# q2 turned by one DMA per tile in place of eight TensorE transposes and a VectorE evacuation

## What was changed

One DMA per tile, issued by SyncE, writes q2 transposed from SBUF to SBUF; TensorE's transposes of q2 and VectorE's copy are gone. q2T keeps the 1536, so VectorE once sums w2T over its eight chunks and multiplies by -1536 (`offset`), and a matmul of ones with that row block is added to each product. w2T and q2T are f16. The four tiles have four q2T buffers, the products alternate between two PSUM banks, and SyncE's loop is unrolled: the load of group n+3, the four transposing DMAs of group n, the stores of group n.

```diff
@@ sync
-            with sp.Fori(2, NG - 1) as n:
-                load(n + 1)
-                store(n - 2)
-            for n in range(NG - 3, NG):
+            def turn_q2(n, t):
+                if t < QUANT_V:
+                    sp.wait_ge(s_q2, n * QUANT_V + t + 1)
+                else:
+                    sp.wait_ge(s_q2g, n * (GT - QUANT_V) + t - QUANT_V + 1)
+                if not (isinstance(n, int) and n == 0):
+                    sp.wait_ge(s_o, (n - 1) * GT + t + 1)
+                sp.dma_start_transpose(out=q2T[:, t, :, :], in_=q2[:, t, :]).then_inc(ld_q2T[t], 16)
...
+            for n in range(NG):
+                if n + 3 < NG:
+                    load(n + 3)
+                for t in range(GT):
+                    turn_q2(n, t)
                 store(n)
@@ tensor
-            def turn_q2(n, t):
...
-                for k in range(FC):
-                    last = pe.transpose(ps[:, k, :], q2[:, t, k * P:(k + 1) * P], ident16[:, :])
-                last.then_inc(s_q2t, 1)
             def result(n, t):
-                pe.wait_ge(s_q2T, n * GT + t + 1)
-                if t and shared2(n):
-                    pe.wait_ge(s_out, n * GT + t)
-                _, buf, ps = place2(n, t)
+                pe.wait_ge(ld_q2T[t], 16 * (n + 1))
+                if isinstance(n, int) and n == 0 and t == 0:
+                    pe.wait_ge(s_corr, 1)
+                if shared2(n) and t >= 2:
+                    pe.wait_ge(s_out, n * GT + t - 1)
+                ps = place2(n, t)
+                pe.matmul(ps, ones16[:, :], corr[:, :], start=True, stop=False)
                 for k in range(FC):
-                    last = pe.matmul(ps, q2T[:, buf, k, :], w2T[:, k, :], start=(k == 0), stop=(k == FC - 1))
+                    last = pe.matmul(ps, q2T[:, t, k, :], w2T[:, k, :], start=False, stop=(k == FC - 1))
                 last.then_inc(s_o, 1)
@@ tensor, step
                     for t in range(2, GT):
                         turn_probs(n, t)
-                if tail:
-                    turn_q2(k, 0)
...
                 if tail:
-                    result(k, 0)
-                    turn_q2(k, 2)
-                    result(k, 1)
-                    turn_q2(k, 3)
-                    result(k, 2)
+                    for t in range(3):
+                        result(k, t)
                 if front:
                     for t in range(GT):
                         turn_q1(n, t)
@@ vector
-            def copy2(n, t):
...
-                dve.tensor_scalar(q2T[:, buf, :, :].rearrange("p k s -> p (k s)"),
-                                  ps.rearrange("p k s -> p (k s)"), MAGIC, None, ALU.subtract)\
-                   .then_inc(s_q2T, 1)
+            def offset():
+
+                dve.wait_ge(s_wT, 3)
+                dve.tensor_reduce(w2sum[:, :], w2T[:, :, :].rearrange("p k d -> p d k"), AX.X, ALU.add).then_inc(s_wa, 1)
+                dve.wait_ge(s_wa, 3)
+                dve.tensor_scalar(corr[:, :], w2sum[:, :], -MAGIC, None, ALU.mult).then_inc(s_corr, 1)
@@ vector, step
                 if first:
                     copy_weights(1)
                     copy_weights(2)
+                    offset()
                 if front:
                     copy1(n)
```

More of the change, by code:

```diff
@@ L94, in gated_xattn_ffn @@
         w1T = sb("w1T", [P, DC, F], BF16)
-        w2T = sb("w2T", [P, FC, D], BF16)
+        w2T = sb("w2T", [P, FC, D], F16)
         absum8 = sb("absum8", [P, 2, FC])
@@ L175, in gated_xattn_ffn @@
         q2 = sb("q2", [P, GT, F], F16)
-        q2T = sb("q2T", [P, GT, FC, P], BF16)
+        q2T = sb("q2T", [P, GT, FC, P], F16)
+        corr = sb("corr", [P, D], F16)
+        w2sum = sb("w2sum", [P, D])
+        ones16 = sb("ones16", [P, P], F16)
         res = sb("res", [P, B, D])
         ps_z = bank("ps_z", [P, ZB, HALF])
-        ps_q2 = bank("ps_q2", [P, FC, P], F16)
+        ps_q2 = bank("ps_q2", [P, 512])
         ps_o = bank("ps_o", [P, 512])
@@ L191, in gated_xattn_ffn @@
         ps_w = ps_z[:, 0:2, :].rearrange("p b f -> p (b f)").bitcast(BF16)
-        ps_w2 = (ps_z[:, 2, :].bitcast(BF16), ps_q2[:, :, :].rearrange("p k s -> p (k s)").bitcast(BF16))
+        ps_w2 = (ps_z[:, 2, :].bitcast(BF16), ps_q2[:, :].bitcast(BF16))
         ps_m = ps_o[:, 0:2]
@@ L233, in gated_xattn_ffn @@
             ("s_vh", "s_rstdh", "s_ms2", "s_rrms2", "s_k2", "s_c2"))
-        s_q2, s_q2t, s_q2T, s_o, s_out, st_out = (sem(s) for s in
-            ("s_q2", "s_q2t", "s_q2T", "s_o", "s_out", "st_out"))
+        s_q2, s_o, s_out, st_out, s_corr = (sem(s) for s in ("s_q2", "s_o", "s_out", "st_out", "s_corr"))
+        ld_q2T = [sem(f"ld_q2T{t}") for t in range(GT)]
         def place2(n, t):
             if isinstance(n, int) and n == NG - 1 and t:
-                return ps_f[:, t - 1, :].bitcast(F16).rearrange("p (k s) -> p k s", k=FC), t, ps_z[:, t - 1, 0:D]
-            return ps_q2[:, :, :], t % 2, ps_o[:, 0:D]
+                return ps_z[:, t - 1, 0:D]
+            return (ps_q2[:, 0:D] if t % 2 else ps_o[:, 0:D])
         def shared2(n):
@@ L306, in _ @@
             pool.memset(ones[:, :], 1.0).then_inc(s_const, 1)
+            pool.memset(ones16[:, :], 1.0).then_inc(s_const, 1)
             pool.memset(ones_row[:, :], 1.0).then_inc(s_const, 1)
@@ L312, in _ @@
             pool.memset(b1_rows[:, :], 0.0).then_inc(s_const, 1)
-            pool.wait_ge(s_const, 14)
+            pool.wait_ge(s_const, 15)
             def bias_parts():
@@ L672, in hidden, with result @@
                   .then_inc(s_z, 1)
-            def turn_q2(n, t):
[L675 to L678, removed]
-                if t and shared2(n):
-                    pe.wait_ge(s_q2T, n * GT + t)
-                ps, _, _ = place2(n, t)
-                for k in range(FC):
-                    last = pe.transpose(ps[:, k, :], q2[:, t, k * P:(k + 1) * P], ident16[:, :])
-                last.then_inc(s_q2t, 1)
-            def result(n, t):
-                pe.wait_ge(s_q2T, n * GT + t + 1)
-                if t and shared2(n):
-                    pe.wait_ge(s_out, n * GT + t)
-                _, buf, ps = place2(n, t)
-                for k in range(FC):
-                    last = pe.matmul(ps, q2T[:, buf, k, :], w2T[:, k, :], start=(k == 0), stop=(k == FC - 1))
+            def result(n, t):
+                pe.wait_ge(ld_q2T[t], 16 * (n + 1))
[5 more added lines that the diff above has]
+                pe.matmul(ps, ones16[:, :], corr[:, :], start=True, stop=False)
+                for k in range(FC):
+                    last = pe.matmul(ps, q2T[:, t, k, :], w2T[:, k, :], start=False, stop=(k == FC - 1))
                 last.then_inc(s_o, 1)
@@ L730, in step @@
                     turn_w1()
-                if tail:
-                    turn_q2(k, 1)
                 if first:
@@ L746, in step @@
                     result(k, 3)
-            pe.wait_ge(s_const, 14)
+            pe.wait_ge(s_const, 15)
             pe.wait_ge(s_ident, 3)
@@ L906, in finish @@
                 at = dyn(res, n * GT + t)
-                dve.scalar_tensor_tensor(out=at, in0=place2(n, t)[2].unsqueeze(1), scalar=a2[:, t:t + 1],
+                dve.scalar_tensor_tensor(out=at, in0=place2(n, t).unsqueeze(1), scalar=a2[:, t:t + 1],
                                          in1=at, op0=ALU.mult, op1=ALU.add).then_inc(s_out, 1)
@@ L976, in step @@
                     gate(n)
-                if tail:
-                    copy2(k, 0)
                 if front:
@@ L984, in step @@
                     attended(n, 1)
-                if tail:
-                    copy2(k, 1)
                 if front:
@@ L993, in step @@
                     row_max1(n)
-                if tail:
-                    copy2(k, 2)
                 if front:
@@ L1005, in step @@
                     quantise1(n, 0)
-                if tail:
-                    copy2(k, 3)
                 if front:
```

## The computation

```python
def rms_norm(x):
    return x * rsqrt(mean(x * x, -1) + EPS)
def act_quant(x):                       # per row
    scale = 127.0 / clip(max(abs(x), -1), 1e-05)
    return clip(round(x * scale), -128, 127) / scale
def weight_quant(w):                    # -1, 0, 1 times a scale
    scale = 1.0 / clip(mean(abs(w)), 1e-05)
    return clip(round(w * scale), -1, 1) / scale
def bitlinear158(x, w, b):
    return einsum('bsd,od->bso', act_quant(rms_norm(x)), weight_quant(w)) + b
def ffn(x):
    h = gelu(silu(bitlinear158(x, w1, b1)), approximate=False)
    return bitlinear158(layer_norm(h, ln_g, ln_b), w2, b2)

x = x + tanh(g_xattn[0]) * attention(layernorm(x), ctx, mask)
x = x + tanh(g_ffn[0]) * ffn(layernorm(x))
```

## Where the time went without the edit

| what | value |
|---|---|
| time, median of 3 (lowest to highest) | 210.79 us (208.67 to 214.72) |
| the profiled execution: its time, its span | 208.67 us, 208.7 us |
| busy TensorE / VectorE / ScalarE / GpSimd | 130.6 / 140.0 / 118.1 / 116.6 us |
| chain that ended last, by engine | VectorE 29%, TensorE 23%, GpSimd 22%, issue 12%, DMA 7%, ScalarE 5% |
| busy share of the 16 DMA engines in each fortieth of the span, in tenths | 3990042000032000003301000000110000200002 |
| store of 256 KB, issue to landing (median of 8) | 2.1 us |
| load of x, 512 KB; of ctx, 512 KB; issue to landing (medians of 4) | 3.6 us; 4.8 us |

### Profiler output for the unedited kernel

How to read it: one execution, slowest core, us unless ns; L and a number is a source line. 1 busy time by engine, 2 the same in 40 slices (tenths; PEclk the granted TensorE clock), 3 DMA queues, 4 the chain that set the end, 5 groups by cost and what they waited for, 6 DMA issues and landing times.

```text
span 208.7 us, 2270 instructions
## 1 busy us (share of the span) xinstructions
PE 130.6 (63%) x621; PEld 74.4 (36%) x626; DVE 140.0 (67%) x282; ACT 118.1 (57%) x206; POOL 116.6 (56%) x167
## 2 busy tenths in 40 slices
PE   0293844799823594985739869993969429300194
PEld 0372534247311041744521355472611027100172
DVE  1314499600289985399999672679995965889853
ACT  0337930156599875669873754495848693625000
POOL 5740024290016999764596977603999493790540
PEclk9997575557995555699695555578585556955559
DMA  3990042000032000003301000000110000200002
GB/s 113 322 371 24 2 126 78 3 3 0 0 104 97 0 0 0 3 0 119 108 25 50 0 0 0 0 0 0 50 51 2 0 2 0 72 28 0 0 3 101
DMA packets 8603, 9.70 MB, mean 46 GB/s; under 512 B 777, under 2 KB 8081, under 8 KB 8594
## 3 DMA queue, kind: packets, MB, share of 16 engines
q1 hardware_dynamic: 7712, 8.39, 11.8%
q10 hardware_dynamic: 882, 1.21, 1.6%
HBM read 7.48 MB, written 2.10 MB: 46 GB/s over the span
## 4 chain that ended last, share of the span: by engine, by line
DVE 29%; PE 23%; POOL 22%; issue 12%; DMA 7%; ACT 5%; SPq 1%; DVEq 0%; POOLq 0%
DMA w_in<-in_L_ffn_w_dram 7%; POOL h_y L401 5%; POOL x_c L337 5%; DVE amax L873 5%; POOL h_y L403 3%; DVE h_y L868 3%; PE ps_f L630 3%; POOL rstd_h L391 2%; PE ps_z L670 2%; DVE x L795 2%; ACT h_s L522 2%; PE ps_q L683 2%; PE ps_o L692 2%; PE ps_f L641 2%; DVE m_st L801 2%
## 5 line engine op out<-in xcount | busy, mean ns | idle before, releaser
L670 PE MATMUL ps_z<-w1T,qT 128*128 128x512 bf16 x59 | 27.6, 557 | 11.5 <-DVE rT L848 6.7
L510 ACT ACTIVATE h_s<-ps_z,a 128x512 f32<-128x512 f32 x32 | 20.9, 685 | 19.6 <-PE ps_z L671 19.5
L868 DVE SCALAR_TENSOR_TENSOR h_y<-h_y,rstd_h,lnb 128x1024 f32<-128x1024 f32 x16 | 23.6, 1514 | 9.6 <-POOL h_y L403 7.6
L683 PE MATMUL ps_q<-ident,q 128*128 128x128 f16 x104 | 11.0, 268 | 23.2 <-DVE q L891 21.2
L528 ACT ACTIVATE h_g<-h_y 128x1024 f32<-128x1024 f32 x16 | 16.8, 1054 | 10.3 <-DVE h_y L868 10.3
L692 PE MATMUL ps_o<-w2T,q2T 128*128 128x256 bf16 x104 | 17.9, 329 | 7.5 <-DVE res L907 7.5
L522 ACT ACTIVATE h_s<-h_g,nmu 128x1024 f32<-128x1024 f32 x16 | 18.2, 1137 | 6.5 <-DVE nmu L852 6.5
L403 POOL TENSOR_TENSOR h_y<-h_y,lng 128x1024 f32<-128x1024 f32 x8 | 20.5, 2562 | 0.7
L620 PE MATMUL ps_f<-ident,x_c 128*128 128x128 f32 x32 | 10.7, 437 | 13.9 <-DMA ctx_in<-in_ctx_dram 8.9
L408 POOL TENSOR_SCALAR q<-h_y,c 128x1024 f16<-128x1024 f32 x12 | 15.3, 1271 | 6.4 <-DVE c L886 5.7
L873 DVE TENSOR_REDUCE amax<-h_y 128x1 f32<-128x1024 f32 x16 | 18.8, 1206 | 0.0
(11 more groups left out here) (134 smaller groups left out, 301.1 us busy)
## 6 DMA issues: line engine op xcount, KB each, us to landing
x_in<-in_x_dram SPq DMA_DIRECT2D x4, 512.0 KB, 3.6
ctx_in<-in_ctx_dram SPq DMA_DIRECT2D x4, 512.0 KB, 4.8
w_in<-in_L_ffn_w_dram SPq DMA_DIRECT2D x2, 1024.0 KB, 13.9
out_dram<-res SPq DMA_DIRECT2D x8, 256.0 KB, 2.1
lng<-in_L_ffn_ln_g_dram ACTq DMA_DIRECT2D x1, 512.0 KB, 9.7
lnb<-in_L_ffn_ln_b_dram ACTq DMA_DIRECT2D x1, 512.0 KB, 9.4
b_rows<-b_part ACTq DMA_DIRECT2D x9, 2.0 KB
b_in<-in_L_ffn_b_dram ACTq DMA_DIRECT2D x1, 128.0 KB, 8.4
```

The source lines that it names most:

```text
L510: act.activation(h_s[:, t, h * HALF:(h + 1) * HALF], ps_z[:, i % ZB, :], ACT.Silu, scale=a1[:, t:t + 1]).then_inc(s_silu, 1)
L670: pe.matmul(z, qT[:, t, c, :], w1T[:, c, h * HALF:(h + 1) * HALF], start=(c == 0), stop=False)
L683: last = pe.transpose(ps[:, k, :], q2[:, t, k * P:(k + 1) * P], ident16[:, :])
L868: dve.scalar_tensor_tensor(out=h_y[:, t, :], in0=h_y[:, t, :], scalar=rstd_h[:, t:t + 1], in1=lnb[:, :], op0=ALU.mult, op1=ALU.add).then_i ...
```

## Timing with the edit

Change in run time: +6.0%.

The kernel after takes 222.64 us (median of four, 220.99 to 223.10), the kernel before 209.81 us beside it; the ratio is 1.060, with a 95% interval of 1.052 to 1.068. The change makes the kernel slower by 12.8 us in the medians; the spans of the two profiled executions lie 12.0 us apart.

What follows compares the result with a forecast made beforehand. VectorE was taken to bound the kernel. The terms 2.7 + 4 - 2 + 5 summed to about 10 us added, giving 220.5 us, between 210 and 234, with chances 0.09 faster, 0.15 within 2%, 0.76 slower.

Steps and rivals of the forecast that it cites:

- The sum and its follower: First reduction over 2048 elements and its small follower, on the chain behind the copy of w2T: about 2.7 us added.
- The transposing DMA waits behind the load in the third step: Third step: first transposing DMA issued after the load at 95.9, landing near 103; 6 us less two saved copies, +4.
- The 128 small transposes of TensorE mostly hide: TensorE's removed transposes of q2: mostly hidden work; no separate size given.
- the next step gains 2 us through its saved copies: Step following the third: gains 2 us.
- At the end nothing hides the transfers: Kernel end: four transfers begin at 197.5, last lands at about 209; final addition near 211 instead of 206.2, +5 us.
- The step after is even: Second step following the third: no gain or loss.
- The rival that I gave 206 us: Whole kernel: DMA lands in 2 to 3 us, tiles overlap, end free, copies saved, TensorE freed; no separate chance given.

## Afterwards

### Why the prediction was right on the time, and wrong in its parts

The main cause of the slowdown is where the change puts two things in their queues. Each makes a wait on the chain that ends last. The sum of w2T stands in VectorE's queue ahead of the copy that starts the hidden layer and costs 4.0 us there; SyncE issues the first group's transposing DMAs behind a load that must wait until x_in is free, and VectorE then idles 5.2 us for the first product. With the sum moved to an idle time of the second step and the DMAs issued ahead of the load, the kernel took 210.01 us (204.97 to 212.89) beside 210.96 for the kernel before, so with both waits gone no difference is left that these runs can tell. At least two smaller costs remain in the trace of the change, 1.8 us at the end and 1.8 us in the third step's readout, and what the removed work gives back, 2.9 us behind the first product of the third step, stands against them. The forecast of 220.5 us lay 2.1 us under the 222.64 measured, and that was partly luck, through errors that cancel: it had 2.7 us for the sum of w2T, 4 for the third step, -2 for the fourth, 0 for the fifth and 5 for the end, and the trace has 4.0, 5.5, -0.2, -0.1 and 1.8, with 0.95 us more in the second step.

- "The sum and its follower cost about 2.7 us." The place was right, the size was not: the sum took 3.58 us and its follower 0.29, and the copy behind them started 4.0 us later. I priced it by an absolute maximum over neighbours (1.18 ns an element); the sum reads with a step of 256 elements, writes 256 results and took 1.75 ns an element. Which of the differences costs the time is not shown. Put into the kernel before by itself, the sum made it 6.5 us slower, and its trace had that copy 4.3 us later; the rest went with a lower granted clock in the third step.
- "The transposing DMA waits behind the load in the third step; less two saved copies, +4 us." The mechanism was right, though 6 us less two copies of 0.69 us is 4.6 and not 4: issuing the DMAs first brought the wait between the last x1 addition and `finish` from 8.4 to 3.1 us. The step as a whole cost 5.5 us, for what I left out is the granted clock of TensorE. Of it 1.8 us are the slower readout (next point), which the change caused, and 1.7 us are slow scores ahead of it, which the kernel before has as well when only the sum of w2T is added to it; against that kernel the step cost 3.8 us. Later in the step 2.9 us came back: two copies of about 0.6 us each are gone from VectorE's queue, and two of its instructions ran faster (the multiplication to h_y took 1.76 us in place of 3.06, the quantisation 1.16 in place of 2.00), for a reason that no run here shows.
- "The 128 small transposes of TensorE mostly hide; the next step gains 2 us through its saved copies." This failed: the step gained 0.2, for two reasons. The copies freed only 0.9 us ahead of the mean that ScalarE and GpSimd wait for (3.53 to 3.07 us from the last x1 addition to `finish`, 2.98 to 2.57 from there to the mean); the first copy had lain in a wait for the readout, the last behind the mean. And the clock took 0.5 us back. The removed transposes had not merely been hidden work: they had stood in the gap ahead of the readout, TensorE's eight matmuls of the probabilities with ctx. Without them those took 3.78 us in the third and in the fourth step, at a granted 0.50, where the kernel before had 1.97 and 3.27. With the transposes put back as idle work, their results read by nobody, the readout took 2.09 and 2.04 us, and the two steps were 1.6 and 2.1 us shorter than in the kernel after; the fourth was then 2.3 us shorter than before, about the 2 us of the forecast. The two levels are 1.2 and 2.4 GHz; the Trainium skill, "TensorE: Matmul & The Clock Gate", Part 1, says that the gate lets half of the pulses through when the array has been idle and all of them when it has been busy. These traces agree in part: with the idle transposes the granted clock was 0.50 up to the readout and 0.97 behind it, but it had been 0.50 from 88 to 99.5 us as well, where the trace has TensorE busy without a break.
- "At the end nothing hides the transfers: +5 us." Direction right, size wrong: +1.8. I took 2.5 us between landings and 4.5 us to the first; the first landed after 3.3 us and none of the others was waited for. The products behind it followed each other at the low clock, 1.9 us each at first. The pieces were of about 250 bytes, as assumed, but a piece took about 23 ns and not 51 (22.1% of 16 x 220.7 us less 11.8% of 16 x 208.7 us, over 16,896 packets). With TensorE doing the last group as before, the end fell from 10.5 to 8.9 us. For one block of 128x128 the Trainium skill, "VectorE: DVE Perf Modes", section "The three transpose paths", has 390 ns on TensorE and 1309 ns by DMA. No run here moved a single block; for a whole tile the order is the same, 0.6 to 1.1 us for eight blocks on TensorE and 0.7 for the copy, against 3.3 us from issue to landing.
- "The step after is even." It was, within 0.1 us. The second step, up to the third row maximum, brought 0.95 us that I had not priced. The same stretch took 49.3 to 52.0 us in the eight traces, so this size is within what they vary.

The rival that I gave 206 us needed landings after 2 to 3 us, transfers that overlap and an end that costs nothing. The transfers overlapped, and the first landed after 3.3 us and not 4.5, so the DMA itself was cheaper than forecast; but the end still cost 1.8 us, and the DMA's place in the queue made VectorE wait.

What stays open: how much is clock of the 6.5 us that the sum of w2T added to the kernel before, and of the 8.3 us that moving it to the second step took off the kernel after. The traces show 4 us at the sum itself; the rest differs from run to run with the granted clock, and no run here fixed that clock.

### What to carry to other kernels

Read the place in the queue of work that is done once before its size: 4 us on VectorE stood in idle time in the second step and cost their full length in the first. When a transfer that feeds the chain moves to a queue with loads, look at what the load ahead of it waits for; a queue in program order passes that wait on. And before small TensorE work is taken out as hidden, see whether it stands in a gap ahead of long matmuls.

### What the runs showed of the hardware

- Eight transposes of 128x128 f16 in a gap of 0.69 us changed the speed of the next eight matmuls (f32, 128x256): in the third and fourth steps of the eight profiled kernels these took 2.0 to 2.1 us with the transposes in four cases of six (3.0 and 3.3 in the other two), and 3.4 to 3.8 us without them in all of ten. In the second step, where the granted clock was 1.00 ahead of the same gap, they took 1.99 us in all eight without any transposes.
- A transposing DMA of a 128x1024 f16 tile from SBUF to SBUF moves as 1,056 packets of about 250 bytes, lands 3.3 us after its issue in the median of sixteen and 5.1 us after it beside a load of 1 MB, and four are issued in 5.4 us, in 7.2 beside that load.
- A VectorE sum over 2048 f16 elements with a step of 256 elements, to 256 results, takes 3.58 us (3.58 in bf16 too). One over 2048 neighbouring f32 values to eight results takes 2.29 us.
